# First batch of a mixer: decay and dt rows spread on TensorE instead of through DRAM

### What is the reference?

```python
dt = jax.nn.softplus(dt + dt_bias)             # (b, l, 16 heads)
A = -jnp.exp(A_log)
dA = jnp.exp(dt * A)                           # "decay"
x_mean = xi.reshape(b, l, H, D_HEAD).mean(axis=-1)
u = (dt * x_mean)[..., None] * Bm              # dt * x_mean is "gain"; Bm is (b, l, 16 heads, 16 states)
def step(h, inp):
    dA_t, u_t, C_t = inp
    h = dA_t[..., None] * h + u_t
    y_t = jnp.sum(h * C_t, axis=-1)
    return (h, y_t)
y = jnp.einsum('blh,ih->bli', y, W_h2i)
y = y * jax.nn.silu(z)
out = jnp.einsum('bli,di->bld', y, W_out) + residual
```

### What does the change do?

In batch 0 the sixteen rows of decay and gain are no longer stored to DRAM. TensorE multiplies them with a constant 0/1 matrix, `head_spread`, that stands in each of the four 32-partition strips. Four turns of four matmuls each, at slot 28, put the two halves of decay into `ps_m` and the two halves of gain into `ps_o` and `ps_t`; after the first turn, each turn waits for the one before. VectorE multiplies gain with B at slot 29 out of PSUM, which GpSimd did before, and scans at slots 30 and 31 with the decay read from PSUM. Up to slot 32 of batch 0, ScalarE and GpSimd take a slot's weight piece ahead of the slot's other work, not behind it; the last steps of the dt chain stand up to two slots later. The residuals of batch 1 move from slots 25 and 26 to 30 and 31. In all later batches the keys are loaded six slots later. Batches 1 to 3 keep the way through DRAM.

```diff
-    DT_STEPS = ((2, 3, 4, 4, 4, 5, 6),) + ((3, 4, 5, 6, 7, 9, 10),) * 3
+    DT_STEPS = ((2, 3, 4, 5, 5, 6, 7, 8),) + ((3, 4, 5, 6, 7, 9, 9, 10),) * 3
+    PIECES_FIRST = 32
+    SPREAD_AT = 28
-    GAIN_ROWS_AT = (28, 27, 31, 31)
-    GAIN_SPREAD_AT = (30, 28, 32, 32)
-    U_AT = (32, 32, 34, 34)
+    GAIN_ROWS_AT = (26, 27, 31, 31)
+    GAIN_SPREAD_AT = (28, 28, 32, 32)
+    U_AT = (29, 32, 34, 34)
-    REST_AT = ((25, 25, 26, 26), (36, 38, 40, 42), (9, 9, 10, 10))
+    REST_AT = ((30, 30, 31, 31), (36, 38, 40, 42), (9, 9, 10, 10))
...
+            for j in range(TB):
+                sp.dma_start(head_spread[32 * j:32 * j + H, :, :], dram["spread"]).then_inc(s_rest, 16)
...
-                    if m == DT_AT[b] + DT_STEPS[b][5]:
+                    if b and m == DT_AT[b] + DT_STEPS[b][6]:
                         sp.wait_ge(s_decay, b + 1)
                         rows_out("decay_rows", decay, s_drow)
...
-                    if m == GAIN_ROWS_AT[b]:
+                    if b and m == GAIN_ROWS_AT[b]:
                         sp.wait_ge(s_gain, b + 1)
                         rows_out("gain_rows", gain, s_grow)
...
-                if (a := batch_at(slot, 4 - PERIOD)) is not None and a:
+                if (a := batch_at(slot, 10 - PERIOD)) is not None and a:
                     load_keys(a)
...
+            def low_pieces(slot):
+
+                for v in LOW_AT:
+                    if LOW_AT[v] == slot + LEAD:
+                        low_weights(v)
+
...
+                if b == 0 and m <= PIECES_FIRST:
+                    low_pieces(slot)
                 if b < B:
...
-                    if m == U_AT[b]:
-                        pool.wait_ge(s_gspread, 32 * (b + 1))
+                    if b and m == U_AT[b]:
+                        pool.wait_ge(s_gspread, 32 * b)
...
+            def first_input(k):
+
+                dve.wait_ge(s_spread, TB * TB)
+                dve.wait_ge(s_bc, 4)
+                nc.vector.tensor_tensor(bsb[:, k, :], (ps_o, ps_t)[k][:, :], bsb[:, k, :], ALU.mult).then_inc(s_u, 1)
+
             def scan(b, k):
                 dve.wait_ge(s_u, NS * b + k + 1)
-                if k == 0:
-                    dve.wait_ge(s_dspread, 32 * (b + 1))
-                nc.vector.tensor_tensor_scan(state[:, k, :], state[:, k, :], bsb[:, k, :], 0.0,
+                if k == 0 and b:
+                    dve.wait_ge(s_dspread, 32 * b)
+                nc.vector.tensor_tensor_scan(state[:, k, :], state[:, k, :] if b else ps_m[:, k, :], bsb[:, k, :], 0.0,
                                              ALU.mult, ALU.add).then_inc(s_scan, 1)
...
+            def high_pieces(slot):
+
+                for v in HIGH_AT:
+                    if HIGH_AT[v] == slot + LEAD:
+                        high_weights(v)
+
...
+                if b == 0 and m <= PIECES_FIRST:
+                    high_pieces(slot)
...
+            def spread_first():
+
+                pe.wait_ge(s_decay, 1)
+                pe.wait_ge(s_gain, 1)
+                homes = (ps_m[:, 0, :], ps_m[:, 1, :], ps_o[:, :], ps_t[:, :])
+                for turn in range(TB):
+                    if turn:
+                        pe.wait_ge(s_spread, TB * turn)
+                    for j in range(TB):
+                        if turn == j == TB - 1:
+                            pe.wait_ge(s_spread, TB * TB - 1)
+                        what, k = divmod((j + turn) % TB, NS)
+                        part = slice(32 * j, 32 * j + 32)
+                        nc.tensor.matmul(homes[NS * what + k][:, j * P:(j + 1) * P], head_spread[part, k, :],
+                                         (decay, gain)[what][part, :], start=True, stop=True, tile_position=(32 * j, 0)
+                                         ).then_inc(s_spread, 1)
...
+                if b == 0 and m == SPREAD_AT:
+                    claim(s_u, 2)
+                    spread_first()
```

More of the change, by code:

```diff
@@ L117, in stream_phase @@
         state_sum = sb("state_sum", [P, NS, P])
+        head_spread = sb("head_spread", [P, NS, P])
         convw = sb("convw", [P, KI, 4])
@@ L218, in stream_phase @@
         s_decay, s_drow, s_dspread = sem("decay_ready"), sem("decay_rows_out"), sem("decay_spread")
+        s_spread = sem("first_rows_spread")
         s_gain, s_grow, s_gspread = sem("gain_ready"), sem("gain_rows_out"), sem("gain_spread")
@@ L485, in _ @@
             sp.wait_ge(s_pad, 6)
+            for j in range(TB):
+                sp.dma_start(head_spread[32 * j:32 * j + H, :, :], dram["spread"]).then_inc(s_rest, 16)
+            sp.wait_ge(s_pad, 7)
             sp.dma_start(gate_w[:, :, 0:E], dram["gate_w"]).then_inc(s_gw, 16)
@@ L501, in _ @@
                             freed(b, w)
-                    if m == DT_AT[b] + DT_STEPS[b][5]:
+                    if b and m == DT_AT[b] + DT_STEPS[b][6]:
                         sp.wait_ge(s_decay, b + 1)
                         rows_out("decay_rows", decay, s_drow)
-                    if m == DT_AT[b] + DT_STEPS[b][6]:
+                    if b and m == DT_AT[b] + DT_STEPS[b][7]:
                         if b == 1:
                             sp.wait_ge(s_out, TB)
-                        sp.wait_ge(s_drow, 64 * (b + 1))
+                        sp.wait_ge(s_drow, 64 * b)
                         spread("decay_rows", state, s_dspread)
@@ L514, in _ @@
                                 sp.dma_start(wh2i[i * H:(i + 1) * H, :], w_pieces[:, p, :]).then_inc(s_hrows, 16)
-                    if m == GAIN_ROWS_AT[b]:
+                    if b and m == GAIN_ROWS_AT[b]:
                         sp.wait_ge(s_gain, b + 1)
                         rows_out("gain_rows", gain, s_grow)
-                    if m == GAIN_SPREAD_AT[b]:
-                        sp.wait_ge(s_grow, 64 * (b + 1))
+                    if b and m == GAIN_SPREAD_AT[b]:
+                        sp.wait_ge(s_grow, 64 * b)
                         spread("gain_rows", gains, s_gspread)
@@ L636, in _ @@
             nc.gpsimd.memset(wh2i[:, :], 0.0).then_inc(s_pad, 1)
+            nc.gpsimd.memset(head_spread[:, :, :], 0.0).then_inc(s_pad, 1)
             nc.gpsimd.memset(gate_w[:, :, :], 0.0).then_inc(s_pad, 1)
@@ L705, in _ @@
                         deviations(b + 1)
-                for v in LOW_AT:
-                    if LOW_AT[v] == slot + LEAD:
-                        low_weights(v)
+                if b or m > PIECES_FIRST:
+                    low_pieces(slot)
                 if QUIET <= b + 1 < B and m - 2 in EVAC_AT[b]:
@@ L1063, in _ @@
                         silu_z(b, 7)
+                    if b == 0 and m == U_AT[b]:
+                        for k in range(NS):
+                            first_input(k)
                     if m in (U_AT[b] + 1, U_AT[b] + 2):
@@ L1259, in _ @@
                         if b:
-                            act.wait_ge(s_grow, 64 * b)
+                            act.wait_ge(*((s_grow, 64 * (b - 1)) if b > 1 else (s_spread, 16)))
                         nc.scalar.activation(dtr[:, :], dtl[:, :], ACT.Exp, scale=-1.0).then_inc(s_dtl, 1)
@@ L1265, in _ @@
                         if b:
-                            act.wait_ge(s_drow, 64 * b)
+                            act.wait_ge(*((s_drow, 64 * (b - 1)) if b > 1 else (s_spread, 16)))
                         nc.scalar.activation(decay[:, :], dtx[:, :], ACT.Exp, scale=neg_a[:, 0:1]).then_inc(s_decay, 1)
@@ L1309, in _ @@
                             high_gated(b, i)
-                for v in HIGH_AT:
-                    if HIGH_AT[v] == slot + LEAD:
-                        high_weights(v)
+                if b or m > PIECES_FIRST:
+                    high_pieces(slot)
                 if QUIET <= b + 1 < B and m - 1 in EVAC_AT[b]:
@@ L1387, in head_means @@
                 if b == 0:
-                    pe.wait_ge(s_rest, 16 * 3)
+                    pe.wait_ge(s_rest, 16 * 7)
                 claim(s_gain, b + 1)
```

### Where does the old version spend its time?

The page is one execution under the profiler, slowest core; times in us unless marked ns, Lnnn a source line. Parts: engine busy times, 40 slices in busy tenths (PEclk is TensorE's granted clock), DMA queues, the critical chain, the costliest instruction groups (busy, mean ns, idle before and its releaser), DMA issues. The chain is left out here.

```text
span 1167.9 us, 28720 instructions
## 1 busy us (share of the span) xinstructions
PE 1109.7 (95%) x11466; PEld 669.1 (57%) x11468; DVE 778.0 (67%) x1325; ACT 596.6 (51%) x945; POOL 511.3 (44%) x597
## 2 busy tenths in 40 slices
PE   6979999899999999899999999999999999999996
PEld 5757755445566544566555555556544555555554
DVE  6636768757897665669675787987658455555453
ACT  6635554535665453666544466666632444444443
POOL 6567544324443331354232122110102477777776
PEclk9989999999999999999999999999999999999999
DMA  6333853303471321166330234220225776788640
GB/s 142 105 112 93 187 140 116 67 3 97 91 148 39 123 52 31 42 120 119 91 88 16 70 85 93 84 35 3 76 91 159 206 195 120 171 244 246 187 85 9
DMA packets 119596, 122.07 MB, mean 105 GB/s; under 512 B 25472, under 2 KB 84992, under 8 KB 119344
## 3 DMA queue, kind: packets, MB, share of 16 engines
q1 hardware_dynamic: 101744, 98.59, 32.0%
q0 software_dynamic: 17008, 21.16, 9.6%
q10 hardware_dynamic: 720, 0.61, 0.2%
HBM read 94.63 MB, written 40.77 MB: 116 GB/s over the span
## 5 line engine op out<-in xcount | busy, mean ns | idle before, releaser
L898 DVE TENSOR_REDUCE mx<-ps_m 128x2 f32<-128x1024 f32 x176 | 214.8, 1221 | 147.1 <-PE ps_m L1337 74.9
L1165 ACT ACTIVATE prob<-ps_s 128x1024 f32<-128x1024 f32 x164 | 168.1, 1025 | 214.4 <-PE ps_s L1335 111.0
L2284 PE MATMUL ps_gu<-ring,xgT 128*128 x376 | 176.9, 593 | 1.5 <-DVE xgT L1959 1.0
L1894 POOL DMA_INDIRECT out<-y,dest x92 | 146.6, 1594 | 60.6 <-issue 32.0
L594 POOL TENSOR_TENSOR pieces<-wring,pieces 128x512 fp32r<-128x512 f32 x88 | 116.5, 1329 | 64.8 <-ACT pieces L1134 63.4
L1343 PE MATMUL acc<-xnT_high,pieces 128*128 128x512 f32 x256 | 139.7, 546 | 4.0 <-POOL pieces L594 2.3
L1579 PE MATMUL ps_o<-prob,values 128*32 128x128 f32 x4096 | 139.5, 274 | 0.0
L1579 PEld LDWEIGHTS ps_o<-prob,values 128*32 128x32 f32 x4096 | 113.0, 109 | 36.3 <-issue 32.0
L1161 ACT ACTIVATE prob<-ps_s 128x512 f32<-128x512 f32 x184 | 99.8, 595 | 63.1 <-PE ps_s L1337 62.8
L894 DVE TENSOR_REDUCE mx<-ps_m 128x1 f32<-128x512 f32 x160 | 102.5, 681 | 21.9 <-PE ps_m L1337 21.3
L1337 PE MATMUL ps_s<-q_stack,k_stack 99*32 99x512 bf16 x1296 | 104.1, 380 | 2.7 <-ACT prob L1165 2.7
(11 more groups left out here) (354 smaller groups left out, 2007.0 us busy)
## 6 DMA issues: line engine op xcount, KB each, us to landing
ring<-in_w_experts SPq DMA_DIRECT2D x96, 256.0 KB
wring<-in_w_in SPq DMA_DIRECT2D x80, 256.0 KB, 3.4
q_stack<-part_rows SPq DMA_DIRECT2D x96, 128.0 KB, 4.7
wring<-in_w_out SPq DMA_DIRECT2D x32, 256.0 KB, 3.3
part_rows<-part SPq DMA_DIRECT2D x20, 384.0 KB, 4.1
out<-x SPq DMA_DIRECT2D x4, 1024.0 KB, 5.4
xt<-in_x SPq DMA_DIRECT2D x14, 256.0 KB, 3.5
k_stack<-part_rows SPq DMA_DIRECT2D x48, 64.0 KB, 2.7
```

Source lines behind the costliest of these rows:

```text
L898: nc.vector.tensor_reduce(mx[:, n % G, 2 * u:2 * u + 2], ps_m[:, :, :], AX.X, ALU.max).then_inc(s_max, 2)
L1165: nc.scalar.activation(prob[:, slot % PROB, :, :], ps_s[:, :, :], ACT.Exp, scale=SCALE).then_inc(s_exp, 2)
L1894: pool.indirect_dma_start(out=out[:, :], out_offset=bass.IndirectOffsetOnAxis(ap=dest[:, k, n:n + 1], axis=0), in_=y[:, n % YB, :], in_off ...
L2284: ins = nc.tensor.matmul(ps_gu[p][:, :], xgT[:, p, k * P:(k + 1) * P], weights(own)[:, k * 2 * F:(k + 1) * 2 * F], start=(k == 0), stop=(k ...
```

### How long did it take before?

| what | value |
|---|---|
| median of three runs | 1167.46 us (1167.3 to 1170.01) |
| the profiled execution | 1169.68 us, span 1167.9 us |
| TensorE matmul busy | 1109.7 us, 95% |
| VectorE busy | 778.0 us, 67% |
| ScalarE busy | 596.6 us, 51% |
| GpSimd busy | 511.3 us, 44% |
| granted TensorE clock, mean | 0.994 |

### What did the forecast say?

TensorE, busy for 95% of the span, was taken to bound the kernel. Savings of 7.0, 2.3 (clock) and 2.3 less 2.6 and 1.5 gave 7.5 us, so 1160.0, set to 1160.3 us for late weight loads; range 1156.5 to 1164.8 us.

### Did it help?

The edit hardly moved the run time (-0.29%).

| | kernel before | changed kernel |
|---|---|---|
| median of 20 runs each, same chips | 1169.26 us | 1165.76 us |
| lowest and highest | 1167.03 to 1171.58 us | 1164.05 to 1168.93 us |
| ratio, 95% interval | | 0.9971 [0.9963, 0.9979] |
| profiled execution, its span | 1169.68 us, 1167.9 us | 1166.06 us, 1164.3 us |

By that ratio the kernel is faster by 0.29%, 3.4 us, a little less than half of the 7.5 us that the sum had. The time of 1165.76 us lies above the forecast range of 1156.5 to 1164.8 us. Of the 5.5 us between it and the forecast of 1160.3 us, 1.8 us are the kernel before, whose median was 1169.26 us here and 1167.46 us in the three runs that the forecast started from.

A forecast was written before the change was run, and what follows sets the result against it.

The forecast's parts named there:

- the sum: Whole kernel: 7.0 + 2.3 (clock) + 2.3 - 2.6 - 1.5 = 7.5 us saved, so 1160.0 us.
- the 7.0 us wait would go: Batch 0: TensorE's wait for GpSimd's weight piece goes with both spreads in PSUM and the multiplication on VectorE: 7.0 us.
- the slow clock behind it would come back for about 2.3 us: Block after the 7.0 us wait: matmuls 0.43 us apart instead of 0.23; about 2.3 us return if the clock holds.
- the trip through DRAM was behind that wait: GpSimd idles until 70.56 us for gain rows, multiplies 2.50 us, then halves the piece TensorE has awaited since 68.4 us.
- the 2.3 us wait for a piece would be replaced by one for the gain, of 2.6 us: Slot 28: gain near 57.2 us, TensorE there at 54.6 us; 2.6 us of waiting cancels the 2.3 us saved.
- the spread would cost 1.5 us: Slot 28 on TensorE: sixteen small matmuls in four turns, three waits between turns, estimated 1.5 us; 64 such take 1.95 us.
- the clock would hold: Condition for regaining about 2.3 us after the 7.0 us wait, where the granted clock was 0.66 in 70 to 80 us.
- The keys: Later batches: the keys' later load touches nothing that TensorE waits for, so 0.

### Why was the prediction right in part and wrong in size?

**Main cause.** The change takes out a wait of TensorE of 7.0 us, which the trip of the gain through DRAM held up, and more than half of that comes back at once, because TensorE now does the spreading itself: the changed kernel runs at 0.9971 [0.9963, 0.9979] of the kernel before, 3.4 us less. The spread takes 4.2 us of TensorE, where 1.5 us were forecast. Right before it TensorE stops for 2.2 us to wait for the gain; behind that stop the granted clock falls, which makes up 1.2 of the 4.2 us and costs 1.5 us more in the next block. With the same columns in one turn of four matmuls instead of four serial ones, the kernel was 4 us faster (0.9938 of the kernel before, against 0.9973 for the changed kernel run beside it). That kernel fills each bank from one strip only, so decay and gain of three quarters of the tokens are wrong in it; it prices the turns and is no replacement.

**That the 7.0 us wait would go, and that the slow clock behind it would come back for about 2.3 us: right.** The difference between the traces moves by 7.1 us from slot 28's block to slot 36 (+5.0 to -2.1 us), and by 2.0 us over slot 36's block.

**That the trip through DRAM was behind that wait: right, but by a longer chain than the one named.** The prediction had GpSimd halve the piece too late, because its wait for the gain rows stood ahead. With only the order changed, so that the piece came ahead of that wait, TensorE passed slot 36 7.2 us earlier and then waited 8.0 us at slot 38 for the scan's output; the kernel took 1.0018 of the time before. The gain rows, there at 70.6 us, bounded slot 38 as well as slot 36. The shorter trip moves both: in the changed kernel the scan begins at 61.70 instead of 71.86 us, and with the pieces' order undone in it neither wait came back.

**That the 2.3 us wait for a piece would be replaced by one for the gain, of 2.6 us: right, in its size partly by luck.** It measured 2.2 us. The first matmul on the gain started at 56.18 us, 1.0 us sooner than the 57.2 us forecast for the gain, and TensorE stood there at 54.0 us, 0.6 us sooner than forecast; the two misses cancel in part. The wait was also partly cover: with the spread two slots later TensorE waited 1.7 us at the same slot for a piece.

**That the spread would cost 1.5 us: wrong, the term that failed.** It took 4.2 us. The estimate took the 64 small matmuls that the trace shows in one stream (1.95 us), scaled them down to sixteen, and added three waits. It went wrong twice. The trace has two rows for each fp32 matmul, so those 64 rows are 32 matmuls, and the sixteen of the spread are 32 rows: 1.0 us of such a stream, not 0.5. And the waits were priced far too low. The row tiles of a turn write four different banks, and each turn may write them only once the turn before is done, so a turn costs its whole latency. At full clock, as the kernel with the spread two slots later shows, turns begin 0.67 us apart, the last matmul waits once more, and the spread takes 3.04 us; with the four tiles in one turn, and so with four matmuls instead of sixteen, it takes 1.15 us. No run has the sixteen matmuls without the waits; by the stream's pace they would take about 1.0 us, an estimate from the 64 rows in 1.95 us, so that the waits would make up about 2 of the 3.04 us. The Trainium skill, "TensorEngine Tiling (Array Packing)", Gotcha 1, states why the turns must wait: different row tiles cannot access the same PSUM bank simultaneously, and software has to see to it. No run here lets them collide. The Trainium skill's page "TensorE: Matmul & The Clock Gate", Part 3, states that tiles of a pack start about 4 ns apart. The trace has the four starts of the first turn at 56.18 (two of them), 56.19 and 56.20 us, within 0.02 us, which agrees as far as hundredths of a us can tell.

**That the clock would hold: wrong, by omission.** The sum gave the slow clock back at slot 36 and did not ask whether the new wait would take it at slot 28. It did: the changed kernel shows 0.81 in 60 to 70 us. That is 1.2 of the spread's 4.2 us (4.2 against 3.04 at full clock) and 1.5 us in the block behind (+3.5 to +5.0 us). The low level is 1.2 GHz (a granted clock of 0.50): matmuls of the block start 0.43 us apart instead of 0.23. The four turns are not what it needs. With a stop of 3.0 us (the changed kernel with the pieces' order undone) the clock fell inside the stop, 0.35 us before TensorE's next matmul, as it also fell inside the stops of 7.0 us (kernel before) and 8.0 us (pieces' order alone). With a stop of 2.2 us it fell once the spread had begun, 0.7 us into it in the changed kernel, 0.3 us in the same kernel with the one register operation more, and 0.9 us with one turn instead of four. With a stop of 1.7 us, three microseconds of full blocks and then the four turns, it stayed at 1.00. So did it in the kernel before after a stop of 2.3 us that full blocks followed. So the stop of 3.0 us was enough by itself; whether the row-tile matmuls behind a stop of 2.2 us help it along is open.

**The sum.** The two missed terms are 2.7 us (spread, 4.2 instead of 1.5) and 1.5 us (clock in slot 28's block), 4.2 us together. The forecast had TensorE 7.5 us ahead at slot 38 and the changed kernel is 4.1 us ahead there; with the spread in one turn it is 7.3 us ahead. The rest is small and partly cancels: a wait for the gain 0.4 us shorter than forecast, 0.3 us less from the clock at slot 36, and 0.7 us gained at the very start, before slot 26, that was not forecast. There three matmuls of the first block start 0.4 to 0.6 us apart in the trace of the kernel before and none does in the changed one; no run ties that to the change.

**The keys.** Forecast at 0, and open. With the keys loaded where they were, the kernel took 0.9987 [0.9972, 1.0002] of the kernel before, against 0.9973 [0.9960, 0.9986] with the later load. The intervals overlap, but the medians of ten runs each are 1168.05 and 1165.36 us, and eight of the ten with the later load are below all ten without it. So up to 2.7 us of the saving may hang on the keys' later load, though the traces are level at slot 38 (0.2 us apart) and show no wait of TensorE that the keys' place brings or takes away.

### What carries over to other kernels?

Work that is moved onto the engine that bounds the kernel has to be priced by its latency where it is serial, not by its throughput: four turns of four matmuls, with waits between them, took 3.04 us at full clock for columns that stream in 1.15 us as one turn of four. Rows of a trace are not instructions: count on a known line how many rows one matmul makes before you scale by them. A round trip through memory can be worth removing when two consumers in a row hang on it; reordering around it alone only hands the wait to the second. And where a change puts a new stop of the matmul engine into its stream, price what a fallen clock would do to the work behind it: here a stop of 2.2 us ahead of the spread came with 1.2 us more in the spread and 1.5 us in the next block.

### What was not expected of the hardware?

The granted clock falls in other places too, and not in the same ones from run to run of nearly the same program: in the profiled execution of the changed kernel it was 0.91 in 890 to 910 us and 0.75 in 1150 to 1162 us, with 1.00 in both for the kernel before; the changed kernel with one register operation more in the expert phase had 1.00 and 0.87. The two traces' difference shrinks there, from -5.3 us (at 781 us) to -3.6 us at the end. It had moved before that too: -4.1 us at slot 38, -3.6 us at 177 us, -2.3 us at 400 us, behind a wait for the product with C that is 1.8 instead of 0.7 us long, and -5.4 us at 604 us. That the end of the trace shows about what batch 0 saved is the sum of such shifts. The busy times of the changed kernel in those stretches:

```profile
890.00:910.00 20.00, 18.20 (x54) 9.10 (x53) 12.61 (x29) 3.17 (x6) 6.61 (x7) 0.91 0.83 273
...
1150.00:1162.00 12.00, 5.22 (x17) 3.10 (x15) 2.38 (x5) 2.98 (x5) 7.75 (x5) 0.75 0.04 2
```

So a saving of 3 us early in the span can be blurred by 1 to 3 us that the clock gives or takes later, and one trace's end is a poor measure of it; a matched matmul right behind the change is a better one. In the same way, a wait for the rows of the maxima near 580 us is 2.2 us long in the trace of the kernel before, 0.8 us in that of the same kernel with another order of pieces in batch 0, and absent from the traces of the changed kernel and its variants, whichever slot loads their keys. It is part of the move from -2.3 to -5.4 us.
